# A new order of the woven steps, and a second set of tiles for the last image's pyramid

## What was changed

On ScalarE, `square` and `sums_high` now come before `high` in a step. `left` is cut in two halves at lags 4 and 6. `first_out`, `second_out` and `third_out` go from lags 3, 5, 6 to 5, 7, 8. On VectorE the pyramid's pieces come after `box_add` and before `spec_add`, and `odd_rows` goes from lag 4 to 6. On TensorE `rows1` is cut into two halves of 256 columns at lags 3 and 4 (before: one piece of 512 columns at lag 2), `low2` goes from lag 4 to 6, and `low3` from 5 to 7. For the last image's odd groups, `uw`, `L2` and the PSUM banks of the three levels have a second set, in memory and banks that the spectral and box work has finished with; there the waits for the group before become waits for the one before that.

```diff
+        uws = [a.rearrange("p (c r n) -> p c r n", c=4, r=2) for a in (work[:, 5120:6144], conv_mem[:, 0:1024])]
-        L2 = conv_mem[:, 4096:4352].rearrange("p (c n) -> p c n", c=4)
+        L2s = [conv_mem[:, at:at + 256].rearrange("p (c n) -> p c n", c=4) for at in (4096, 1024)]
+        def odd(m):
+            return 1 if m > 8 * (B - 1) and m % 2 else 0
+        def before(m):
+            return m - 1 if m > 8 * (B - 1) else m
 # TensorE
-            def rows1(m):
-                pe.wait_ge(S["uw_ready"], m + 1)
-                if m:
-                    pe.wait_ge(S["l1_ready"], m)
+            def rows1(m, half):
+                if half == 0:
+                    pe.wait_ge(S["uw_ready"], m + 1)
+                    if m:
+                        pe.wait_ge(S["l1_ready"], before(m))
                 for r in range(2):
-                    last = mm(ps[:, 6, :].rearrange("p (c n) -> p c n", c=4), d1v[:, r, :], uw[:, :, r, :], start=r == 0, stop=r == 1)
-                last.then_inc(S["rows1_done"], 1)
+                    last = mm(ps[:, (6, 0)[odd(m)], 256 * half:256 * half + 256].rearrange("p (c n) -> p c n", c=2), d1v[:, r, :],
+                              uws[odd(m)][:, 2 * half:2 * half + 2, r, :], start=r == 0, stop=r == 1)
+                if half:
+                    last.then_inc(S["rows1_done"], 1)
 # low2, low3, first_out, second_out, third_out: banks (7, 1)[odd(m)] and (6, 0)[odd(m)],
 # L2s[odd(m)], and waits for before(m) in place of m
...
-                m = group_at(n, 2)
-                if m is not None:
-                    rows1(m)
-                m = group_at(n, 4)
+                for half in range(2):
+                    m = group_at(n, 3 + half)
+                    if m is not None:
+                        rows1(m, half)
+                m = group_at(n, 6)
                 if m is not None:
                     low2(m)
...
-                m = group_at(n, 5)
+                m = group_at(n, 7)
                 if m is not None:
                     low3(m)
 # ScalarE
-                for lag, stage in ((3, first_out), (5, second_out), (6, third_out)):
+                for lag, stage in ((5, first_out), (7, second_out), (8, third_out)):
                     m = group_at(n, lag)
                     if m is not None:
                         stage(m)
+                for half in range(2):
+                    m = group_at(n, 4 + 2 * half)
+                    if m is not None:
+                        left(m, half)
+                if 5 <= n < C * B + 5:
+                    square(n - 5)
+                if 2 <= n < C * B + 2:
+                    sums_high(n - 2)
                 if n < C * B:
                     high(n)
-                if 2 <= n < C * B + 2:
-                    sums_high(n - 2)
-                if 5 <= n < C * B + 5:
-                    square(n - 5)
...
-                m = group_at(n, 4)
-                if m is not None:
-                    left(m)
 # VectorE
                 if 4 <= n < C * B + 4:
                     box_add(n - 4)
+                for lag, stage in ((0, columns_start), (1, columns_end), (2, right), (6, odd_rows), (11, pyramid_add)):
+                    m = group_at(n, lag)
+                    if m is not None:
+                        stage(m)
                 if n < C * B:
                     spec_add(n)
+                if 2 <= n < C * B + 2:
+                    sums_low(n - 2)
                 k = image_of_stats(n, 5)
                 if k is not None:
                     stats_reduce(k)
-                for lag, stage in ((4, odd_rows), (0, columns_start), (1, columns_end), (2, right), (11, pyramid_add)):
-                    m = group_at(n, lag)
-                    if m is not None:
-                        stage(m)
-                if 2 <= n < C * B + 2:
-                    sums_low(n - 2)
```

More of the change, by code:

```diff
@@ L208, in build @@
         thi, tlo = f16parts(conv_mem, 2048), f16parts(conv_mem, 3072)
-        uw = work[:, 5120:6144].rearrange("p (c r n) -> p c r n", c=4, r=2)
+        uws = [a.rearrange("p (c r n) -> p c r n", c=4, r=2) for a in (work[:, 5120:6144], conv_mem[:, 0:1024])]
         L1 = [work[:, 6144 + 512 * e:6656 + 512 * e].rearrange("p (c n) -> p c n", c=4) for e in range(3)]
-        L2 = conv_mem[:, 4096:4352].rearrange("p (c n) -> p c n", c=4)
+        L2s = [conv_mem[:, at:at + 256].rearrange("p (c n) -> p c n", c=4) for at in (4096, 1024)]
         R = [work[0:64, 7680 + 512 * e:8192 + 512 * e].rearrange("p (c n) -> p c n", c=4) for e in range(3)]
@@ L330, in _ @@
                 sp.wait_ge(S["right_added"], m + 1)
-                sp.wait_ge(S["left_added"], m + 1)
+                sp.wait_ge(S["left_added"], 2 * m + 2)
                 if g and k + 2 < B:
@@ L553, in box2, with low @@
                 last.then_inc(S["box2_done"], 1)
-            def rows1(m):
-                pe.wait_ge(S["uw_ready"], m + 1)
-                if m:
-                    pe.wait_ge(S["l1_ready"], m)
-                for r in range(2):
-                    last = mm(ps[:, 6, :].rearrange("p (c n) -> p c n", c=4), d1v[:, r, :], uw[:, :, r, :], start=r == 0, stop=r == 1)
-                last.then_inc(S["rows1_done"], 1)
-            def low(src, dv, at, half):
-                o = ps[:, 7, at:at + 4 * half].rearrange("p (c n) -> p c n", c=4)
+            def rows1(m, half):
[3 more added lines that the diff above has]
+                        pe.wait_ge(S["l1_ready"], before(m))
+                for r in range(2):
+                    last = mm(ps[:, (6, 0)[odd(m)], 256 * half:256 * half + 256].rearrange("p (c n) -> p c n", c=2), d1v[:, r, :],
+                              uws[odd(m)][:, 2 * half:2 * half + 2, r, :], start=r == 0, stop=r == 1)
+                if half:
+                    last.then_inc(S["rows1_done"], 1)
+            def low(src, dv, bank, at, half):
+                o = ps[:, bank, at:at + 4 * half].rearrange("p (c n) -> p c n", c=4)
                 mm(o, dv[:, 0, :], src[:, :, 0:2 * half:2], start=True, stop=False)
@@ L571, in low2 @@
                 if m:
-                    pe.wait_ge(S["l3_placed"], m)
-                low(L1[m % 3], d2v, 0, 64).then_inc(S["low2_done"], 1)
+                    pe.wait_ge(S["l3_placed"], before(m))
+                low(L1[m % 3], d2v, (7, 1)[odd(m)], 0, 64).then_inc(S["low2_done"], 1)
             def low3(m):
@@ L577, in low3 @@
                 pe.wait_ge(S["l2_placed"], m + 1)
-                low(L2, d3v, 256, 32).then_inc(S["low3_done"], 1)
+                low(L2s[odd(m)], d3v, (7, 1)[odd(m)], 256, 32).then_inc(S["low3_done"], 1)
             def sums(k):
@@ L743, in first_out @@
                 for q in range(2):
-                    last = act.activation(L1[m % 3][:, 2 * q:2 * q + 2, :].rearrange("p c n -> p (c n)"), ps[:, 6, 256 * q:256 * q + 256], ident,
+                    last = act.activation(L1[m % 3][:, 2 * q:2 * q + 2, :].rearrange("p c n -> p (c n)"), ps[:, (6, 0)[odd(m)], 256 * q:256 * q + 256], ident,
                                           bias=norms[k % 2][:, 1, 2 * g + q:2 * g + q + 1], scale=norms[k % 2][:, 0, 2 * g + q:2 * g + q + 1])
@@ L750, in second_out @@
                 if m:
-                    act.wait_ge(S["low3_done"], m)
-                src = ps[:, 7, 0:256].rearrange("p (c n) -> p c n", c=4)
-                act.activation(L2, src, ACT.Copy).then_inc(S["l2_ready"], 1)
+                    act.wait_ge(S["low3_done"], before(m))
+                src = ps[:, (7, 1)[odd(m)], 0:256].rearrange("p (c n) -> p c n", c=4)
+                act.activation(L2s[odd(m)], src, ACT.Copy).then_inc(S["l2_ready"], 1)
                 act.activation(L1[m % 3][0:32, :, 0:64], src[0:32], ACT.Copy)
@@ L760, in third_out, with left @@
                 act.wait_ge(S["l2_placed"], m + 1)
-                src = ps[:, 7, 256:384].rearrange("p (c n) -> p c n", c=4)
+                src = ps[:, (7, 1)[odd(m)], 256:384].rearrange("p (c n) -> p c n", c=4)
                 act.activation(L1[m % 3][0:16, :, 0:32], src[0:16], ACT.Copy)
                 act.activation(R[m % 3][0:16, :, 0:32], src[32:48], ACT.Copy).then_inc(S["l3_placed"], 1)
-            def left(m):
-                k, g = m // 8, m % 8
+            def left(m, half):
+                k, gi = m // 8, 2 * (m % 8) + half
+                act.wait_ge(S["norm_ready"], k + 1)
                 act.wait_ge(S["uw_ready"], m + 1)
[L768 to L771, removed]
+                xo = X[1 - k % 2][:, 2 * gi:2 * gi + 2, :, 0:128].rearrange("p c r w -> p (c r) w")
+                act.activation(xo, xo, ident, bias=norms[k % 2][:, 5, gi:gi + 1], scale=norms[k % 2][:, 4, gi:gi + 1]
+                               ).then_inc(S["left_added"], 1)
             columns_out(0)
@@ L1174, in channels4 @@
                 return X[1 - m // 8 % 2][:, 4 * (m % 8):4 * (m % 8) + 4, :, :]
-            uo = uw.rearrange("p c r n -> p (c r) n")
             def columns_start(m):
                 if m:
```

(8 more changed lines are left out.)

## The program it belongs to

```python
x = x + conv3x3(gn(x), weight) + bias            # layer 0
x = x + spectral(gn(x), coeff_real, coeff_imag, proj)   # layer 1: 32x32 modes of an FFT, mixed, back
x = x + box17(gn(x))                             # layer 2: 17x17 mean, zero padded
x = x + pyramid(gn(x))                           # layer 3: three levels of low-pass and 2x downsampling,
                                                 # each put into the top left quarter
```

## The kernel as it stood

| what | value |
|---|---|
| median of 3 runs | 1223.85 us |
| the profiled execution's own time | 1225.73 us |
| its span in the trace | 1223.9 us |
| TensorE (PE) busy | 1064.5 us (87%) |
| VectorE (DVE) busy | 911.7 us (74%) |
| ScalarE (ACT) busy | 619.4 us (51%) |
| GpSimd (POOL) busy | 344.4 us (28%) |

### Profiler output for the unedited kernel

How to read it: one execution, slowest core, us unless ns; L and a number is a source line. 1 busy time by engine, 2 the same in 40 slices (tenths; PEclk the granted TensorE clock), 3 DMA queues, 4 the chain that set the end, 5 groups by cost and what they waited for, 6 DMA issues and landing times. The chain is left out here.

```text
span 1223.9 us, 28330 instructions
## 1 busy us (share of the span) xinstructions
PE 1064.5 (87%) x11476; PEld 931.4 (76%) x11476; DVE 911.7 (74%) x2189; ACT 619.4 (51%) x1263; POOL 344.4 (28%) x213
## 2 busy tenths in 40 slices
PE   0699989998999899999896888799998999899665
PEld 0699989998999899999784666577776777677433
DVE  7388838886787768865685666778887888888875
ACT  5323352334432442124463656567776777677654
POOL 0344014411343034411122333333332333333000
PEclk9999989999999999999997999999998999899998
DMA  9563177506861566100006000002443444441234
GB/s 393 199 252 133 54 306 268 215 20 275 317 231 40 235 261 254 73 1 1 1 13 263 1 1 1 1 1 77 131 133 110 138 138 138 133 143 70 104 155 189
DMA packets 27452, 167.41 MB, mean 137 GB/s; under 512 B 3168, under 2 KB 3296, under 8 KB 11872
## 3 DMA queue, kind: packets, MB, share of 16 engines
q1 hardware_dynamic: 23904, 141.04, 31.5%
q10 hardware_dynamic: 3456, 25.17, 5.0%
HBM read 107.47 MB, written 58.72 MB: 136 GB/s over the span
## 5 line engine op out<-in xcount | busy, mean ns | idle before, releaser
L379 PE MATMUL ps<-Whi,conv_mem 128*128 128x128 f16 x2048 | 346.1, 220 | 8.0 <-POOL conv_mem L803 8.0
L380 PE MATMUL ps<-Wlo,conv_mem 128*128 128x128 f16 x2048 | 346.1, 220 | 0.0
L381 PE MATMUL ps<-Whi,conv_mem 128*128 128x128 f16 x2048 | 346.0, 220 | 0.0
L823 POOL TENSOR_TENSOR conv_mem<-x,conv_mem 128x512 f16<-128x512 f32 x128 | 173.6, 1356 | 333.1 <-ACT conv_mem L720 333.0
L379 PEld LDWEIGHTS ps<-Whi,conv_mem 128*128 128x128 f16 x2048 | 201.5, 98 | 8.6 <-POOL conv_mem L803 5.7
L380 PEld LDWEIGHTS ps<-Wlo,conv_mem 128*128 128x128 f16 x2048 | 201.5, 98 | 0.0
L381 PEld LDWEIGHTS ps<-Whi,conv_mem 128*128 128x128 f16 x2048 | 201.6, 98 | 0.0
L720 ACT ACTIVATE conv_mem<-x 128x512 f16<-128x512 f32 x128 | 80.3, 627 | 156.3 <-DVE x L1126 154.0
L803 POOL TENSOR_TENSOR conv_mem<-conv_mem 128x1161 f16<-128x1161 f32 x32 | 74.2, 2321 | 253.7 <-ACT conv_mem L633 253.7
L1130 DVE TENSOR_TENSOR conv_mem<-ps,conv_mem 128x512 f16<-128x512 f32 x128 | 88.2, 689 | 72.5 <-ACT conv_mem L727 72.5
L525 PE MATMUL ps<-cst,work 128*128 128x256 f32 x512 | 139.7, 397 | 0.0
(11 more groups left out here) (210 smaller groups left out, 1857.9 us busy)
## 6 DMA issues: line engine op xcount, KB each, us to landing
x<-x_pairs SPq DMA_DIRECT2D x32, 1024.0 KB, 6.3
out<-x SPq DMA_DIRECT2D x32, 1024.0 KB, 4.1
x_dram<-x ACTq DMA_DIRECT2D x24, 1024.0 KB, 6.9
x<-x_dram SPq DMA_DIRECT2D x24, 1024.0 KB, 6.4
conv_mem<-x_blocks SPq DMA_DIRECT2D x32, 580.5 KB, 3.7
work<-x_blocks SPq DMA_DIRECT2D x32, 580.5 KB, 3.8
x<-coeff SPq DMA_DIRECT2D x8, 1024.0 KB, 5.9
cst<-const SPq DMA_DIRECT2D x1, 1290.0 KB, 21.9
```

The costliest lines, as they stand in the source:

```text
L379: mm(o, xh, Whi[:, d, :], start=d == 0, stop=False)
L380: mm(o, xh, Wlo[:, d, :], start=False, stop=False)
L381: last = mm(o, xl, Whi[:, d, :], start=False, stop=d == 3)
L823: gp.tensor_tensor(xlo[n % 4].rearrange("p r w -> p (r w)"), X[1 - n // C % 2][:, n % C, :, :].rearrange("p r w -> p (r w)"), xhi[n % 4].r ...
```

## A guess before measuring

Early steps were taken as bound by a loop of waits, the woven steps by busy engines, TensorE most. The terms 24 + 15 + 5 = 44 us gave 1180 us, with a range of 1158 to 1203 us.

## Timing with the edit

The edit saved 4.2% of the run time.

The changed kernel takes 1171.3 us (median of four runs, 1170.52 to 1173.42) against 1223.95 us: a ratio of 0.9577, 95% interval 0.956 to 0.9594, 52.7 us less. The span of the profiled execution fell from 1223.9 to 1171.6 us.

The account below looks back on a forecast made before the run.

Parts of the forecast that it names:

- the early steps: First 41 steps, no pyramid: cutting the 3.19 us loop leaves TensorE at 2.5 to 2.6 us a step, about 24 us.
- the woven stage: Steps 41 to 127, with pyramid work: 4 to 5% of some 335 us, 15 us.
- the tail: Last groups: 0.4 us for each of eight groups, some 2 us from the last statistics, 5 us in all.
- why not all gaps close: Steps 41 to 127: three engines this busy and single banks leave some gaps, so only 4 to 5% is won.
- the room: Steps 41 to 127: TensorE busy 169.55 of 190 us, so at most 20.5 us, some 11%, can be won.
- The other side: Later lags, pieces ahead of `spec_add` delay `sums_low` 0.3 us or more per woven step; early gains little; 1235 us, slower 0.04.
- a falling clock of TensorE: Early stage: TensorE's clock falls, so the stage gains little; part of the case that ends at 1235 us.

## Review

### Why the prediction was right in its sum, and wrong about VectorE

The main cause of the faster kernel is the new order on ScalarE. Before, `high` of a new channel stood ahead of `sums_high` of an older one. `high` waits for the new channel's `spec_add` on VectorE, `sums_low` on VectorE waits for `sums_high`, and the next `spec_add` stands behind `sums_low` and `box_add`. That closed a loop, 3.19 us long, though TensorE needs only 2.48 us a step. With ScalarE's order alone changed in the kernel before, the time fell from 1223.95 to 1180.66 us, 43.3 us, of which 4.1 us lie ahead of the woven loop, in code that is the same. With it alone undone in the kernel after, the time rose from 1171.3 to 1265.38 us.

Two further parts make up the 52.7 us. The later lags, the halves and the second set took off another 31.9 us: with them added to ScalarE's new order, and VectorE's order left as it was, the kernel took 1148.76 us. VectorE's new order then gave 22.5 us back, to 1171.3 us. So the kernel is fastest without one of its changes.

The forecast was 1180 us, of which 24 us were to come from the early steps, 15 from the woven stage and 5 from the tail. The time was 1171.3 us.

- **The early steps: right.** The forecast read the loop from the chain of waits and said that TensorE would set the pace next at 2.5 to 2.6 us a step, an estimate for which it named no row. TensorE does so at 2.48 us, and the stage shrank by 27.6 us, from 128.2 to 100.6, as against 24.
- **The woven stage: near in size, 18.8 us against 15, but by luck.** The forecast held that the pyramid's work is spread more evenly, and that it now stands where VectorE waited, and counted both as gain. The first was worth more than it thought, and the second is the step that failed. Of the woven stage, ScalarE's order took off 13.7 us and the lags and halves 30.7, and VectorE's new order added 25.6: with VectorE's old order put back in the kernel after, that stage took 305.3 us in place of 330.9.
- **Why that is lost.** In the new order a pyramid piece begins while GpSimd's 1.16 us subtraction, which `high` releases, is under way, and is held up by it. `columns_start` takes 1767 ns in place of 1218, `columns_end` 1681 in place of 1209, a half of `pyramid_add` on average 957 in place of 677, a half of `right` 736 in place of 541. Of the halves only the first is lengthened, the one that meets the subtraction: that of `pyramid_add` took up to 1261 ns, while the second kept about 675. The sum of 0.55, 0.47, 2 x 0.28 and 2 x 0.20 is 2.0 us a group, and it makes VectorE the full engine (216.88 of 220 us). With the old order VectorE stood idle some 0.7 us a group (it worked 209.22 of 220 us), so that a group grew by less, from 13.68 to 14.93 us. With the subtraction cut from 512 to 64 columns, `columns_start` fell to 1229 ns, and the two orders took 1139.26 and 1140.59 us: the loss is gone. The Trainium skill, in "SBUF — State Buffer", section "Who interferes with whom", says that VectorE and GpSimd share a pair of ports as an exclusive lock, and that a VectorE instruction with two SBUF inputs contends with a GpSimd instruction that reads SBUF. This trace agrees: `pyramid_add`, with two SBUF inputs, went from 677 to 957 ns, and `box_add`, which reads one of its inputs from PSUM and ran for 0.52 us beside the same subtraction, stayed at 736 (741 in the kernel before). A full wait for the 0.70 us that were left of the subtraction would have made 1.92 us of `columns_start`; the trace has 1.78. The same section says "Issue order, not op shape, decides who blocks." The traces agree here too: before, a piece that began 0.26 us ahead of the subtraction kept its 1.23 us and the subtraction took 1.99; after, the subtraction was first and kept its 1.16 us.
- **The reason why not all gaps close, and the room: wrong.** The forecast named single banks and three busy engines as the limit. With VectorE's old order TensorE worked 213.16 of 220 us with the same single banks. What held the kernel after back was VectorE's lengthened work. The forecast also took TensorE's busy time as fixed, so that 11% was the most that could be won. A group fell from 15.53 to 13.68 us, by 11.9%, because that time shrank too: away from a change of image and at the same granted clock, 1.00 of full speed, TensorE was busy 14.2 us a group before (71.23 us in five groups), and 13.7 us with no gap left (68.40 of 68.40 us in five).
- **The tail: right in its sum, smaller by 1.1 us.** The forecast put 0.4 us on each of eight groups and 2 us on the last statistics. Two successive groups are 6.13 us apart in place of 6.57, 0.44 us less. From the last `spec_add` to the end of the last statistics it took 24.7 us before and 23.4 after, 1.3 us less. The stage lost 3.9 us of the forecast 5. Half of `rows1` was to overlap ScalarE's work; in fact all of it, 1.73 us a group, left the chain. But `first_out` then stood on ScalarE behind the `third_out` of the group before and a half of `left`, and so only 0.44 us were won. Without the second set a group takes 6.43 us and the kernel 1173.82 us, so the second set is worth some 2.5 us and the other changes the rest.
- **The other side.** The mechanism that was to bring 1235 us, pyramid pieces ahead of `spec_add` that delay `sums_low`, is real but needs the old order on ScalarE: with that put back the kernel took 1265.38 us, because the pieces then stand inside the loop. The other half of it, a falling clock of TensorE, was not there: the granted clock was 1.00 of full speed in the early stage before and 0.99 after, and 0.97 and 0.98 in the woven stage.

Of the 52.7 us, 1.9 lie ahead of the early stage, in code that is the same, and are not explained by the change.

### What to carry to other kernels

When no engine is full, follow the chain of waits through one whole period: an in-order engine can close a loop where an operation that waits for the newest item stands ahead of one that serves an older item. Here the older one moved ahead took some 41 us off the woven loop and lengthened none of VectorE's operations. Once the loop is cut, judge the order of the other engines anew, one engine at a time. A place that fills idle time by the counts can start an operation while GpSimd holds what it needs; compare the mean duration of the same operation before and after, not only its place. An engine that looks full can be full of such lengthened work: here VectorE read 98.6% busy with no more to do.

### What the runs showed of the hardware that was not expected

VectorE operations are not of one length in this kernel: `columns_start`, 128 partitions by 1024 float32 values, took 1.22 us alone and 1.78 us when it began 0.46 us after the start of a 1.16 us subtraction on GpSimd. The one that comes second pays most of what is left of the first (0.56 of 0.70 us); GpSimd's subtraction itself took 1.99 us where VectorE was ahead. The lengthening shows as busy time of the blocked engine and not as a wait. `right`, a `tensor_scalar` with one SBUF tensor input, was lengthened as well, from 541 to 736 ns on average. `box_add`, with one input in PSUM, ran during the subtraction at its usual 736 ns.
